# Scores and products with V in one stream over all heads, one token block ahead, with normalisation over twelve blocks

**Profile.** One profiled execution on the slowest core, in us unless ns is written; L12 is line 12 of the kernel. 1 busy time (PEld: TensorE's weight loads), 2 busy tenths in 40 slices (PEclk: granted clock), 3 DMA queues, 4 the chain that ended last, 5 costly groups with the idle time before them and its releaser, 6 DMA issues.

```text
span 1552.1 us, 31277 instructions; the slowest of 8 cores (1540.9 to 1552.1 us)
## 1 busy us (share of the span) xinstructions
PE 1406.8 (91%) x9224; PEld 808.3 (52%) x9224; DVE 1156.7 (75%) x3058; ACT 789.0 (51%) x1634; POOL 204.9 (13%) x374
## 2 busy tenths in 40 slices
PE   3668999999999999999999999847899999999995
PEld 1445656656656656566566566524444444444442
DVE  4868878778778778778777787754477777677776
ACT  3771677767767776777777677657000100101001
POOL 1000111211212212112112212211100000000000
PEclk9999999999999999999999999958999999999998
DMA  9544433624624624435345337974843233342222
GB/s 249 200 96 76 83 65 60 110 49 69 117 38 81 103 48 83 89 55 90 73 67 94 62 61 120 145 112 102 267 108 133 91 136 109 109 132 86 96 55 82
DMA packets 185892, 155.18 MB, mean 100 GB/s; under 512 B 168544, under 2 KB 168544, under 8 KB 177536
## 3 DMA queue, kind: packets, MB, share of 16 engines
q0 software_dynamic: 15840, 89.73, 25.5%
q1 hardware_dynamic: 169888, 63.45, 19.2%
HBM read 132.19 MB, written 29.36 MB: 104 GB/s over the span
## 4 chain that ended last, share of the span: by engine, by line
PE 68%; DVE 12%; issue 8%; ACT 5%; DMA 4%; SPq 1%; POOL 0%; DVEq 0%; ACTq 0%; POOLq 0%
PE P L367 32%; PE P L448 14%; PE P L462 12%; PE P L401 5%; PE P L418 5%; ACT XB L736 2%; DMA AFM<-OUTH 2%; DVE T L493 2%; DMA QN<-xb 2%; DVE T L496 1%; ACT LNXT L706 1%; DVE XB L611 1%; DVE QR L503 1%; DVE QN L576 1%; DVE QST L510 1%
## 5 line engine op out<-in xcount | busy, mean ns | idle before, releaser
L367 PE MATMUL P<-WH,LNXT 128*128 128x384 bf16 x4096 | 760.7, 327 | 52.8 <-ACT LNXT L706 25.3
L367 PEld LDWEIGHTS P<-WH,LNXT 128*128 128x128 bf16 x4096 | 395.8, 98 | 320.0 <-issue 70.5
L736 ACT ACTIVATE XB<-P 128x512 bf16<-128x512 f32 (+3 forms) x640 | 330.1, 522 | 29.0 <-PE P L401 19.0
L741 ACT ACTIVATE S4B<-XB 128x512 bf16<-128x512 bf16 (+3 forms) x375 | 217.8, 581 | 54.1 <-ACT XB L736 1.7
L401 PE MATMUL P<-QFM,KFM 128*128 128x512 bf16 (+3 forms) x640 | 226.5, 361 | 3.2 <-ACT XB L736 2.1
L448 PE MATMUL P<-LNXT,WH 128*128 128x512 bf16 x1024 | 224.8, 381 | 2.3 <-DMA WH<-attn_sc 2.3
L462 PE MATMUL P<-SW,L2F 128*128 128x512 fp8e4 x1024 | 223.3, 379 | 0.0
L493 DVE TENSOR_TENSOR T<-P,CS 128x256 f32<-128x256 f32 x256 | 107.6, 420 | 113.5 <-PE P L367 112.2
L787 POOL TENSOR_TENSOR S4B<-S4B,TRI 128x128 bf16<-128x128 bf16 x160 | 80.6, 505 | 688.2 <-ACT S4B L741 679.8
L448 PEld LDWEIGHTS P<-LNXT,WH 128*128 128x128 bf16 x1024 | 100.5, 98 | 124.2 <-issue 4.6
L462 PEld LDWEIGHTS P<-SW,L2F 128*128 128x128 bf16 x1024 | 100.2, 98 | 120.8
(11 more groups left out here) (96 smaller groups left out, 1072.8 us busy)
## 6 DMA issues: line engine op xcount, KB each, us to landing
WH<-wqkv POOLq DMA_DIRECT2D x16, 1536.0 KB, 15.5
X<-xb POOLq DMA_DIRECT2D x9, 1024.0 KB, 5.3
out<-X POOLq DMA_DIRECT2D x9, 1024.0 KB, 4.3
XB<-fwt POOLq DMA_DIRECT2D x16, 512.0 KB, 8.8
LNXT<-wout POOLq DMA_DIRECT2D x16, 512.0 KB, 12.1
attn_sc<-AFM SPq DMA_DIRECT2D x15, 512.0 KB, 4.6
XB<-xb SPq DMA_DIRECT2D x7, 1024.0 KB, 7.1
WH<-attn_sc POOLq DMA_DIRECT2D x13, 512.0 KB, 6.1
```

The costliest lines, as they stand in the source:

```text
L367: mm = t.matmul(PQ[m % 2][:, 0:384], LNXT[:, m * E + kc * 128:m * E + (kc + 1) * 128], WH[par][:, kc * 384:(kc + 1) * 384], start=(kc == 0 ...
L736: s.activation(S2B[u % 4][:, 0:nj], PS[u % 4][:, 0:nj], ACTF.Square).then_inc(s2, 1)
L741: s.activation(S4B[u % 8][:, 0:nj], S2B[u % 4][:, 0:nj], ACTF.Square).then_inc(s4, 1)
```

**Starting point.**

| | us |
|---|---|
| median of 3 runs | 1554.66 (1554.28 to 1642.04) |
| profiled execution: own time / span of its slowest core | 1553.65 / 1552.1 |
| TensorE busy | 1406.8 (91%) |
| VectorE busy | 1156.7 (75%) |
| ScalarE busy | 789.0 (51%) |
| GpSimd busy | 204.9 (13%) |

**Task.**

```python
x = x + layernorm(attn(layernorm(x)))           # x: (8, 2048, 2048)
x = x + layernorm(ffn(layernorm(x)))

def attn(x):                                    # 16 heads of 128
    q, k, v = split(x @ w_qkv)
    q, k = layernorm(rope(q)) * g + b, layernorm(rope(k)) * g + b
    a = tril((q @ k.T) ** 4)
    return concat_heads((a / a.sum(-1)) @ v) @ w_out

def ffn(x):                                     # binarised weights
    return x @ (sign(w) * mean(abs(w))).T + bias
```

**Modification.** The attention of all heads becomes one list. A head's last products no longer come out at the end of its period; they stand behind the first score tiles of the next head, with the same lag of four tiles. The list is set one token block ahead of the period: the first scores of a head come at block 15 of the period before. Normalisation is spread over 12 blocks instead of 13, with `final` at block 11 instead of 12 and `gain` at block 14 instead of 15, except in period 16, where `final` stays at block 3 and `gain` at block 8.

```diff
-def attention_steps(h):
-    order = [(i, j) for i in range(NB) for j in range(4 * i + 4)]
+def attention_steps():
+    order = [(h, i, j) for h in range(H) for i in range(NB) for j in range(4 * i + 4)]
+    weigh = [0.35 + 0.65 * width(i, j) / 512 for _, i, j in order]
+    total = sum(weigh[:40])
     slot, place = [], 0
-    for k, (i, j) in enumerate(order):
-        place = max(place + (3 if j == 0 and i > 0 else 0), k + LAG)
+    for k, (h, i, j) in enumerate(order):
+        place = max(place + (3 if j == 0 and k > 0 else 0), k + LAG)
...
-            yield 0.35 + 0.65 * width(i, j) / 512, ("s", h, i, j)
+            yield weigh[k] / total, ("s", h, i, j)
...
+    stream = list(attention_steps())
+    at, done = 0, 0.0
     for p in range(1, H + 2):
-        ua = list(attention_steps(p - 2)) if p >= 2 else []
-        total = sum(weight for weight, _ in ua)
-        done, ia, normed = 0.0, 0, 0
+        normed = 0
...
-                while normed < min(MC, (m + 1) * (16 / 13 if p < H else 4)):
+                while normed < min(MC, (m + 1) * (16 / 12 if p < H else 4) - 1e-6):
...
-                if m == (12 if p < H else 3):
+                if m == (11 if p < H else 3):
                     yield ("final", p - 1, 0, 0)
-                if m == (15 if p < H else 8):
+                if m == (14 if p < H else 8):
                     yield ("gain", p - 1, 0, 0)
...
-                while ia < len(ua) and done <= total * (4 * m + q + 1) / 64:
-                    done += ua[ia][0]
-                    yield ua[ia][1]
-                    ia += 1
+                due = p - 2 + (m + 1 + (q + 1) / 4) / 16
+                while at < len(stream) and done < due - 1e-6:
+                    done += stream[at][0]
+                    yield stream[at][1]
+                    at += 1
...
-        while ia < len(ua):
-            yield ua[ia][1]
-            ia += 1
         if p == H - 1:
             for m in range(11, MC):
                 yield ("wout", m, 0, 0)
+    while at < len(stream):
+        yield stream[at][1]
+        at += 1
```

More of the change, by code:

```diff
@@ L93, in attention_steps @@
         if k < len(order):
-            i, j = order[k]
-            yield 0.35 + 0.65 * width(i, j) / 512, ("s", h, i, j)
+            h, i, j = order[k]
+            yield weigh[k] / total, ("s", h, i, j)
         while done < len(order) and slot[done] <= k:
-            i, j = order[done]
+            h, i, j = order[done]
             yield 0.0, ("pv", h, i, j)
```

**Outcome.** The edit cost 1.8% of the run time.

The changed kernel takes 1581.03 us (median of 4 runs, 1579.21 to 1583.50); the ratio to the kernel before is 1.0175, 95% interval 1.0157 to 1.0193. It is 27 us slower, still within 2% of the kernel before. The ratio rests on fast runs alone; two slow runs of the kernel before (1624 and 1642 us) are left out. The profiled execution took 1583.50 us, its slowest core 1582.0 us.

What follows compares the result with a forecast made beforehand. The prediction took TensorE, running its instructions in order, to bound the fifteen periods with a QKV projection. From 1554.7 us it took off 21.5 us for the mask waits and 1 us net for moved score tiles: about 1532 us, 1520 to 1544.

Steps and rivals of the forecast that it cites:

- The last projecting period: Last period with a QKV projection: about three score tiles of head 14 move into it, plus 1 us.
- The drain, 21.5 us: End of heads 0 to 13: TensorE's wait for GpSimd's causal mask goes, 14 x 20.0/13 = 21.5 us, all on the path.
- The 7.8 us I leave: Projecting periods: TensorE's wait for ScalarE's copies of V, 7.8 us in 770 us, taken to stay unchanged.
- Normalisation over twelve blocks "shifts its work by a block": Normalisation in each period: work shifts by a block, distance from transpose to gain stays three blocks; no time given.
- The tail: After the last projection: hangs on DMA, TensorE's 10.00 us wait stays within some 5 us; moved score tiles give minus 2 us.
- The strongest way to be slower: TensorE reaches first scores before gains are done: 3 us at 15 boundaries, 12 us after last projection, 1590 us; slower by over 2%: 0.04.

**Why the prediction was wrong.**

The forecast was 1532 us (1520 to 1544), faster by 1.5%; measured were 1581 us, slower by 1.75%. That the time stays within 2%, to which it gave 0.81, came true, but not by its mechanism: the time moved the other way.

The main cause: the change put work of VectorE, a second normalisation and a division, between the sign work (three operations of VectorE on the second layer's weights, 4.2 us together) and the next rope, VectorE's rotation of Q and K. A projection can't start until ScalarE has copied V out of the buffer of the projection two blocks earlier, and that copy waits for the rope; so TensorE stood 2.52 us per head where it had stood 0.93 us in two waits. That is 14 x 1.59 = 22 us of the 27 (an estimate from these rows). The last projecting period adds 7.9 us and a lower clock of TensorE in a few periods some more, and the drain, set against a new wait at the start of each head, takes off only 14 x 0.27 = 4 us. With the sign work moved three blocks on and nothing else touched, the changed kernel (with plain DMAs for the transposing ones) fell from 1574.5 to 1534.6 us, below the 1551.4 us of the kernel before with the same DMAs. Some 13 of these 40 us (14 x 0.93, an estimate) are a wait that the kernel before has too; the same move was not tried there.

- **The drain, 21.5 us: right in mechanism, and most of it given back at the same place.** The prediction took the wait for the last mask of a head off the path. It did vanish: no wait for GpSimd is left in 770 us, where there had been 13 of 1.5 us. But VectorE's statistics, two normalisations and a division at the start of a head now stand before the rope, and a wait of 1.29 us for the copy of V took the place of 1.56 us. With the sign work moved and one of the two normalisations put behind that rope the wait fell to 0.76 us and the time by 6 us more than with the sign work moved alone. A drain on the bottleneck engine is slack for the others; taking it away uncovers what they did in it.
- **"The 7.8 us I leave": the step that failed.** The prediction kept TensorE's wait for ScalarE's copies of V as it was, and read only one of its two lines: the other target of the same copy had 5.5 us more, so 13.3 us. In the changed kernel it is 49.9 us in 25 waits. The copy waits for the rope, so this row was a gauge of VectorE's queue, and the change moved VectorE's entries. Per ordinary period: minus 1.56 us of drain, plus 2.53 + 1.29 - 0.45 - 0.49 us for copies is +1.3 us; the periods grew from 59.89 to 61.01 us.
- **Normalisation over twelve blocks "shifts its work by a block": wrong.** Sixteen portions over 12 blocks rather than 13 put two into the block behind the sign work. The prediction checked the distance to the transfers and the gains, not what stands in front of a rope. The first wait behind the sign work grew by 2.07 us, from 0.45 to 2.52 us, and the second, of 0.48 us, is gone. Of the 2.07 us the trace gives 0.5 us to the second normalisation, 0.8 us to the division and the rest to TensorE, which reached the wait 6.74 us after the start of the rope before it instead of 7.55. Moving that normalisation alone took 0.51 us off the wait, as it should, yet the time stayed, since on every core six of twelve periods ran at the lower clock instead of two or three. The division's share was only read, not tried.
- **The tail: right.** Its wait of 10.00 us behind the last projection was to stay within 5 us, and it measured 10.07 us; from the last head's statistics to the end it is 548.4 us against 547.2.
- **The last projecting period: missed, 7.9 us.** The prediction placed the danger of late gains at every head, 3 us each, and set it aside. It came at one head only. The transfers of its normalised Q and K now leave a block earlier, into the loads of the output projection's weights. With plain DMAs, and without five of these loads, the period fell from 67.7 to 62.7 us on the slowest core, from 65.3 to 61.9 us in the mean over the cores, and the time by 3 us; that accounts for a part of the 7.9 us, and the rest was not taken apart.
- **The strongest way to be slower** named late gains at all boundaries and a longer tail, 1590 us. The direction and nearly the size came true, but by another mechanism, so that is luck.

**What to carry to other kernels.**

When every engine walks one list, moving entries for the bottleneck moves them on all engines. Before a shift, list for each engine what stands in front of every operation that frees a buffer, and keep long pieces of work away from where portions double up. A small wait on the bottleneck engine is to be followed to the engine at the end of its release chain, and summed over all targets of the same line, before it is called constant.

**What the hardware showed.**

A wait of TensorE of 2 to 2.5 us can cost more than itself. Around the wait at 878 to 881 us the changed kernel's TensorE was granted full clock, then half of it, the lower of its two levels (1.2 of 2.4 GHz), and was back after some 5 us (stretch and its length in us; busy time of PE, PEld, DVE, ACT and POOL; granted clock, DMA share, GB/s):

```profile
870.00:878.00 8.00, 8.00 (x57) 4.83 (x55) 6.00 (x10) 5.18 (x10) 0.89 (x2) 1.00 0.01 2
878.00:880.90 2.90, 0.44 (x3) 0.05 (x1) 2.69 (x10) 0.36 (x2) 0.00 (x0) 0.96 0.00 0
880.90:883.00 2.10, 2.04 (x7) 0.94 (x8) 1.89 (x9) 1.81 (x4) 0.00 (x0) 0.50 0.02 4
883.00:886.00 3.00, 3.00 (x22) 1.82 (x21) 2.16 (x8) 2.34 (x5) 0.00 (x0) 0.82 0.01 3
886.00:890.00 4.00, 4.00 (x38) 2.73 (x36) 1.72 (x6) 3.21 (x6) 0.00 (x0) 1.00 0.96 178
```

Four projection products took 1.44 us there instead of 0.81, and such a period 62.5 us instead of 61.0. The same wait of 2.53 us one head earlier, at 817 to 820 us, left the clock at 1.00. Over all eight cores and their twelve middle periods, 96 in all, a clock under 0.99 stands in 17 periods of the changed kernel, in 18 of the same kernel with plain DMAs for the transposing ones, in 48 where in addition one normalisation was moved away from the sign work (longest wait 2.4 us), and in none of the two runs with the sign work three blocks later (longest waits 1.6 and 1.1 us). The kernel before has one, right behind a wait of 1.67 us, so no safe length of a wait can be read from these runs. The Trainium skill, in "TensorE: Matmul & The Clock Gate", section "Part 1: The HAM clock gate", says that the clock follows how busy the engine has recently been; the trace agrees, with 0.50 granted right after TensorE had been busy for 0.44 of 2.90 us. It does not say why 0.47 of 3.00 us, one head earlier, left the clock at 1.00.
